# Transposes of P, x and x1 by VectorE block transposes and SBUF-to-SBUF DMAs in a cross-attention and FFN kernel

### What is the reference?

```python
q = layernorm(x) @ Wq.T + bq          # layernorm without gain, eps 1e-5
k = ctx @ Wk.T + bk
v = ctx @ Wv.T + bv
x1 = x + softmax(q @ k.T) @ v         # no scale on the scores
W2 = W + up_aux @ (lora_up @ (lora_down @ down_aux))
out = x1 + layernorm(x1) @ W2.T + b
```

### Which lines change?

The 128 x 128 transposes on TensorE are replaced, but for P and x of the first batch and x1 of the last. ScalarE writes the normalised x, P or normalised x1 to `row`; VectorE transposes each 32 x 32 block of it in one instruction for a tile of 128 x 512, into `p_blocks` or `x_blocks`; and when all four tiles are there, SyncE issues 16 DMAs (`move_blocks`), each of 64 KB between 32 partitions and 32 partitions in runs of 32 f32 (128 bytes), which put the blocks where they belong. They land in the tile of the low part, from which the high part is taken (ScalarE) and subtracted (VectorE for P, GpSimd for x and x1). `x_blocks` serves x and x1 by turns. The transposed x is no longer an input, nor are the statistics sent through DRAM: x is normalised by rows from its own tile, one batch ahead. y is written in place into the x tile. Scores have four banks rather than two. The product order on TensorE is G, the first tile of V, scores, the rest of V, FFN of the batch before, output. The first product that uses a moved operand waits chunk by chunk.

```diff
+    MOVES = NQ * NQ * DMA
...
+        p_blocks = sb("p_blocks", [P, NQ, NT, NT, Q])
+        x_blocks = sb("x_blocks", [P, NQ, NT, NT, Q])
...
+            def move_blocks(blocks, whole, landed):
+
+
+                for a in range(NQ):
+                    for d in range(NQ):
+                        to = full(whole[d * Q:(d + 1) * Q, :, :]).rearrange(
+                            "p c (j a r) -> p (c j) a r", j=NT, a=NQ)[:, :, a, :]
+                        sp.dma_start(to, blocks[a * Q:(a + 1) * Q, d, :, :, :].rearrange("p c j r -> p (c j) r")
+                                     ).then_inc(landed, DMA)
...
+                if not first:
+                    sp.wait_ge(x1_turned, count(b - 1, NT - 1))
+                    move_blocks(x_blocks, x1T_lo, x1T_in)
                 if not last:
-                    ln_to_dram(b + 1, (slot + 1) % 3)
-                for j in range(NT):
-                    if not first:
-
+                    sp.wait_ge(ctx_lo_set, count(b, NT - 1))
+                    load_ctx(b + 1)
+                if not first:
+                    sp.wait_ge(p_turned, count(b - 1, NT - 1))
+                    move_blocks(p_blocks, pT_lo, pT_in)
+                if not last:
+                    sp.wait_ge(g_done, count(b, NT - 1))
+                    sp.wait_ge(xn_turned, count(b, NT - 1))
+                    move_blocks(x_blocks, xnT_lo, xnT_in)
...
+                def hi_of_p(c):
+                    act.wait_ge(pT_in, b * MOVES)
+                    act.activation(pT_hi[:, c, :], full(pT_lo[:, c, :]), ACT.Identity).then_inc(pT_hi_set, 1)
...
+                if not last:
+                    act.wait_ge(ctx_in, (b + 2) * DMA)
+                    for c in range(NT):
+                        hi_of_ctx(b + 1, c)
+                if not first:
+                    for c in range(NT):
+                        hi_of_p(c)
+                if not last:
+                    for c in range(NT):
+                        hi_of_xn(c)
+                norm_of_x1(b, slot, 0, last)
+                norm_of_x1(b, slot, 1, last)
...
+            def lo_of_xn(b, c):
+                pool.wait_ge(xnT_hi_set, count(b, c))
+                pool.tensor_tensor(xnT_lo[:, c, :], full(xnT_lo[:, c, :]), full(xnT_hi[:, c, :]), ALU.subtract
+                                   ).then_inc(xnT_lo_set, 1)
+
+            def lo_of_x1(b, c):
+                pool.wait_ge(x1T_hi_set, count(b, c))
+                pool.tensor_tensor(x1T_lo[:, c, :], full(x1T_lo[:, c, :]), full(x1T_hi[:, c, :]), ALU.subtract
+                                   ).then_inc(x1T_lo_set, 1)
...
+            def turn(blocks, j, source, done):
+                dve.transpose(blocks[:, :, :, j, :], source.rearrange("p (c d r) -> p d c r", d=NQ, r=Q)
+                              ).then_inc(done, 1)
+
+            def turn_p(b, j):
+                dve.wait_ge(p_set, count(b, j))
+                turn(p_blocks, j, row[:, j % 2, :], p_turned)
+
+            def turn_xn(b, j):
+                dve.wait_ge(xn_set, count(b, j))
+                turn(x_blocks, j, row[:, 2 + j % 2, :], xn_turned)
+
+            def turn_x1(b, j):
+                dve.wait_ge(xn1_set, count(b, j))
+                if j == 0:
+
+                    dve.wait_ge(xnT_in, (b + 1) * MOVES)
+                turn(x_blocks, j, row[:, j % 2, :], x1_turned)
...
+                def lo_of_p(c):
+                    dve.wait_ge(pT_hi_set, count(b, c))
+                    lo_of(pT_lo[:, c, :], full(pT_lo[:, c, :]), pT_hi[:, c, :], pT_lo_set)
...
+                    def chunk(c):
+                        if not first:
+                            pe.wait_ge(pT_lo_set, count(b, c))
+                        pe.wait_ge(v_lo_set, count(b, c))
...
+                def x1_chunk(c):
+                    pe.wait_ge(x1T_lo_set, count(b - 1, c))
+
+                for j in range(NT):
+                    g(j)
+                if first:
+                    pe.wait_ge(t_set, 2)
+                    for c in range(NT):
+                        pe.matmul(bank_wf[c][:, :], t2_sb[:, tile(c)], up_sb, start=True, stop=True
+                                  ).then_inc(wf_done, 1)
+                v(0)
+                for j in range(NT):
+                    scores(j)
+                    if first and j >= 2:
+                        first_pT(j - 2)
+                for j in range(1, NT):
+                    v(j)
+                    if first and j < 3:
+                        first_pT(j + 1)
+                if not first:
+                    for j in range(NT):
+                        ffn(b - 1, j, x1_chunk if j == 0 else None)
+                for j in range(NT):
+                    output(j)
```

More of the change, by code:

```diff
@@ L42, in xattn_ffn_kernel @@
     NT = D // P
-    assert S == D == NT * P and B % 3 == 2 and B >= 5
+    NQ = P // Q
+    assert S == D == NT * P and B % 3 == 2 and B >= 5 and NT == NQ
     DDIM, RANK = lora_downT.shape
@@ L137, in xattn_ffn_kernel @@
         bank_gv = [bank("bank_gv0"), bank("bank_gv1")]
-        bank_s = [bank("bank_s0"), bank("bank_s1")]
+        bank_s = [bank(f"bank_s{j}") for j in range(NT)]
         bank_af = [bank("bank_af0"), bank("bank_af1")]
-        bank_t = [bank("bank_t0"), bank("bank_t1")]
         bank_m = bank_gv + bank_af
-        bank_wf = bank_af + bank_t
+        bank_wf = bank_af + bank_s[2:]
         wqk_in = [sem(f"wqk_in{c}") for c in range(NT)]
@@ L150, in xattn_ffn_kernel @@
         zeros_set = sem("zeros_set")
+        warmed = sem("warmed")
         bk_col_in = sem("bk_col_in")
@@ L179, in xattn_ffn_kernel @@
         x_in = [sem(f"x_in{j}") for j in range(NT)]
-        y_out = [sem(f"y_out{k}") for k in range(2)]
+        y_out = sem("y_out")
+        xnT_in = sem("xnT_in")
+        pT_in = sem("pT_in")
+        x1T_in = sem("x1T_in")
         g_done = sem("g_done")
@@ L369, in _, with hi_of_ctx, norm_of_x @@
                 sp.wait_ge(y_set, count(B - 1, j))
-                sp.dma_start(out[B - 1, tile(j), :], y_sb[:, j % 2, :]).then_inc(y_out[j % 2], DMA)
-            for k in range(2):
-                sp.wait_ge(y_out[k], DMA * (1 + B * NT // 2))
+                sp.dma_start(out[B - 1, tile(j), :], x_sb[:, (B - 1) % 3, j, :]).then_inc(y_out, DMA)
+            sp.wait_ge(y_out, DMA * (1 + B * NT))
         @block.scalar
         def _(act):
-            def hi_of_x(b, j):
-                if isinstance(b, int) and b == 0 and j < NT - 1:
-                    act.wait_ge(first_xn_set, j + 1)
-                else:
[L380 to L386, removed]
+            def hi_of_ctx(b, c):
+                act.activation(ctx_hi[:, c, :], ctx_raw[:, c, :], ACT.Identity).then_inc(ctx_hi_set, 1)
+            def norm_of_x(b, slot, j, first=False):
+                if first:
+                    act.wait_ge(offset_set, 1)
+                    to = row[:, j, :]
+                else:
+                    act.wait_ge(offset_set, b + 1)
+                    act.wait_ge(dot_set, count(b, NT - 1))
+                    if j >= 2:
+                        act.wait_ge(xn_turned, count(b - 1, j - 2))
+                    to = row[:, 2 + j % 2, :]
+                act.activation(to, x_sb[:, slot, j, :], ACT.Identity, bias=offset[:, j:j + 1],
+                               scale=rstd[:, j:j + 1]).then_inc(xn_set, 1)
             for e in range(NT):
@@ L398, in _, with first_hi_of_x @@
             act.activation(t1_sb, bank_s[0][0:RANK, :], ACT.Identity).then_inc(t_set, 1)
-            for j in range(NT):
-                hi_of_x(0, j)
+            def first_hi_of_x(j):
+                act.wait_ge(first_xnT_done, j + 1)
+                act.activation(xnT_hi[:, :, tile(j)], spread(bank_s[2 + j % 2]), ACT.Identity
+                               ).then_inc(xnT_hi_set, 1)
+            first_hi_of_x(0)
+            first_hi_of_x(1)
             act.wait_ge(t_done, 2)
             act.activation(t2_sb, bank_s[0][0:UDIM, :], ACT.Identity).then_inc(t_set, 1)
+            first_hi_of_x(2)
+            first_hi_of_x(3)
             for c in range(NT):
@@ L451, in step @@
                 if first:
-                    for j in range(NT):
-                        hi_of_ctx(b, j)
-                else:
-                    hi_of_x1(b - 1, 0)
-                    hi_of_x1(b - 1, 1)
+                    act.wait_ge(ctx_in, DMA)
+                    for c in range(NT):
+                        hi_of_ctx(b, c)
                 hi_of_g(2)
-                if not first:
-                    hi_of_x1(b - 1, 2)
-                    hi_of_x1(b - 1, 3)
                 hi_of_g(3)
-                if not first:
-                    act.wait_ge(s_done, count(b - 1, NT - 1))
-                    for j in range(NT):
-                        hi_of_ctx(b, j)
                 if first:
@@ L489, in of_output @@
-                def of_output(j):
-                    if j >= 2:
-                        norm_of_x1(j - 2)
-                attention_order(of_v, of_scores, of_transposes, of_output)
```

(273 more changed lines are left out.)

498 lines of the change are left out of this document (195 added, 303 removed).

### What did one profiled run look like?

One profiled execution on the slowest core, in us unless ns is written; L12 is line 12 of the kernel. 1 busy time (PEld: TensorE's weight loads), 2 busy tenths in 40 slices (PEclk: granted clock), 3 DMA queues, 4 the chain that ended last, 5 costly groups with the idle time before them and its releaser, 6 DMA issues.

```text
span 1961.2 us, 26370 instructions
## 1 busy us (share of the span) xinstructions
PE 1903.2 (97%) x8796; PEld 1566.8 (80%) x8796; DVE 1380.0 (70%) x2819; ACT 636.5 (32%) x1185; POOL 1075.9 (55%) x936
## 2 busy tenths in 40 slices
PE   7899999999999999999999999999999999999999
PEld 5688878887887888888888878887888888888887
DVE  6777776777677777677767767776777677677764
ACT  4332332323332333333323323233323233333232
POOL 4565446564456564465654465644556644656541
PEclk8999999999999999999999999999999999999999
DMA  7222112222122222122221223221222211222200
GB/s 253 76 76 97 55 65 97 97 76 95 45 76 98 89 84 73 49 95 97 75 99 49 70 98 97 76 96 39 82 97 84 90 57 62 98 97 76 76 17 27
DMA packets 83763, 159.71 MB, mean 81 GB/s; under 512 B 10762, under 2 KB 10762, under 8 KB 83616
## 3 DMA queue, kind: packets, MB, share of 16 engines
q1 hardware_dynamic: 83616, 157.75, 23.7%
HBM read 124.04 MB, written 33.69 MB: 80 GB/s over the span
## 4 chain that ended last, share of the span: by engine, by line
PE 93%; DVE 3%; issue 2%; DMA 1%; ACT 1%; POOL 0%; SPq 0%; DVEq 0%; ACTq 0%; POOLq 0%
PE bank_af L836 12%; PE bank_af L837 12%; PE bank_af L838 12%; PE bank_gv L836 12%; PE bank_gv L838 12%; PE bank_gv L837 11%; PE bank_s L836 6%; PE bank_s L837 6%; PE bank_s L838 6%; PE bank_t L843 6%; DVE xnT_lo L605 1%; DMA ln_rows<-ln_stats 0%; DVE xT_raw L672 0%; DVE xT_raw L668 0%; DMA x_sb<-in_wk 0%
## 5 line engine op out<-in xcount | busy, mean ns | idle before, releaser
L558 POOL TENSOR_TENSOR rstd<-var_eps,minus_half 128x1 f32<-128x1 f32 x128 | 70.3, 549 | 487.0 <-DVE var_eps L760 487.0
L836 PE MATMUL bank_af<-v_hi,rowT_hi 128*128 128x512 f32 x512 | 209.3, 409 | 36.9 <-issue 31.4
L432 ACT ACTIVATE row<-bank_s,shift 128x512 f32<-128x512 f32 x128 | 88.2, 689 | 454.7 <-DVE shift L728 454.7
L536 POOL TENSOR_TENSOR xT_raw<-xT_raw,ln_rows 128x512 f32<-128x512 f32 x125 | 211.1, 1689 | 21.9 <-DMA ln_rows<-ln_stats 21.4
L539 POOL TENSOR_TENSOR xT_raw<-xT_raw,ln_rows 128x512 f32<-128x512 f32 x125 | 217.4, 1739 | 9.8
L836 PE MATMUL bank_gv<-xnT_hi,m_hi 128*128 128x512 f32 x512 | 207.3, 405 | 12.7 <-DVE xnT_lo L605 9.8
L528 POOL TENSOR_TENSOR ln_cols<-var_eps,minus_half 128x4 f32<-128x4 f32 x32 | 33.1, 1033 | 317.6 <-DVE var_eps L619 203.9
L836 PE MATMUL bank_s<-ctx_hi,gT_hi 128*128 128x512 f32 x512 | 202.3, 395 | 0.3 <-ACT row L432 0.3
L837 PE MATMUL bank_af<-v_lo,rowT_hi 128*128 128x512 f32 x512 | 201.0, 393 | 0.0
L838 PE MATMUL bank_gv<-xnT_hi,m_lo 128*128 128x512 f32 x512 | 200.7, 392 | 0.0
L838 PE MATMUL bank_af<-v_hi,rowT_lo 128*128 128x512 f32 x512 | 200.7, 392 | 0.0
(11 more groups left out here) (111 smaller groups left out, 4105.4 us busy)
## 6 DMA issues: line engine op xcount, KB each, us to landing
x_sb<-in_x SPq DMA_DIRECT2D x128, 256.0 KB, 5.9
xT_raw<-in_xT SPq DMA_DIRECT2D x32, 1024.0 KB, 5.2
ctx_raw<-in_ctxT SPq DMA_DIRECT2D x32, 1024.0 KB, 6.0
out<-y_sb SPq DMA_DIRECT2D x128, 256.0 KB, 2.1
ln_rows<-ln_stats SPq DMA_DIRECT2D x32, 512.0 KB, 4.1
x_sb<-in_wq SPq DMA_DIRECT2D x4, 256.0 KB, 5.3
x_sb<-in_wk SPq DMA_DIRECT2D x4, 256.0 KB, 5.8
wkT_raw<-in_wkT SPq DMA_DIRECT2D x1, 1024.0 KB, 10.1
```

The costliest lines, as they stand in the source:

```text
L432: act.activation(row[:, j, :], bank_s[j % 2][:, :], ACT.Exp, bias=shift[:, j:j + 1], accum_out=row_sum[:, j:j + 1]).then_inc(p_set, 1)
L536: pool.tensor_tensor(columns(xT_raw, j), columns(xT_raw, j), ln_row(1), ALU.add).then_inc(centred_set, 1)
L558: pool.tensor_tensor(rstd1[:, j:j + 1], var_eps1[:, j:j + 1], minus_half[:, :], ALU.pow).then_inc(rstd1_set, 1)
L836: pe.matmul(bank_[:, :], l_hi, r_hi, start=(c == 0), stop=False)
```

### How long did it take before?

| | |
|---|---|
| time, median of 3 runs | 1962.09 us (1961.02 to 1963.07) |
| span of the profiled execution | 1961.2 us |
| TensorE matmul busy | 1903.2 us, 97%, 8796 instructions |
| VectorE busy | 1380.0 us, 70% |
| ScalarE busy | 636.5 us, 32% |
| GpSimd busy | 1075.9 us, 55% |
| moved by DMA | 159.71 MB, mean 81 GB/s |

### Did it help?

New time over old: 0.9771, so faster.

The changed kernel takes 1917.21 us (median of 4 runs, 1915.34 to 1919.34) against 1962.43 us for the kernel before (median of 4), a ratio of 0.9771 with a 95% interval of 0.9757 to 0.9785. It is 45 us faster; 112 us were forecast.

What follows compares the result with a forecast made beforehand. TensorE was taken to bound the kernel where the change acts. From 1962 us, 141 us gained (109 transposes, 32 wait) and some 30 us given back to moves made 1850 us, range 1812 to 2180; faster 0.63, same 0.04, slower 0.33.

Steps and rivals of the forecast that it cites:

- What is gained: On TensorE: transposes, 3.5 us a batch, go in 31 of 32 batches (109 us); the output-product wait could hide (32 us).
- 54.5 forecast for the 240 matmuls: On TensorE: a batch's 240 product matmuls, at 0.23 us each, make about 54.5 us of 58.96 us busy.
- its price: On VectorE: twelve added block transposes, put at 0.7 us each.
- its load: VectorE, busy 42.91 of 60 us before, ends near 46 of 55 us, as some work leaves.
- What is given back: Waits for the three block moves of 1 MB fit or cost a microsecond or two a batch, some 30 us.
- The forecast of 8 to 13 us for a move: On the DMA queues: 512 pieces of 128 bytes for each of 16 queues, at 15 to 25 ns a piece.
- The strongest way to a slower kernel: At 35 ns a piece moves take 54 us, DMA queues need 68 us a batch: 2230 us; slower given 0.33.

### Why was the prediction right on the direction and wrong on the size?

**The main cause of the measured outcome.** The change takes the transposes off TensorE and is worth about 131 us, and two thirds of that are lost again because one engine issues the block moves: 16 DMAs at 0.67 us each are 10.7 us a move, and x's move stands behind P's, so the transposed x lands too late for G and for what stands behind it. With the last 6 of x's 16 DMAs issued by ScalarE instead of SyncE, and nothing else changed, the kernel took 1831.15 us rather than 1917.21, against 1962 for the kernel before.

**What is gained: right.** It was argued that TensorE bounds the kernel, that its transposes (3.5 us a batch) and its wait ahead of the output product (1.04 us) lie on the path, and that 141 us could go. With x in time the usual batch takes 54.56 us, against 54.5 forecast for the 240 matmuls, and the kernel is 131 us faster than before; the batches after the loop's branch still take 56.1 us. The 1.04 us wait is gone in every version.

**VectorE: its price right, its load too high.** A block transpose of a 128 x 512 tile was put at 0.7 us; the median is 702 ns in the 248 of x and x1. VectorE was forecast to end near 46 us busy of a batch of 55 us, which is more than before. It is busy 40.66 of 60 us once x is in time, some 37 of 55, and its share of the whole kernel fell from 70% to 62%: more work left it than was counted. So it had room, as was argued, and the forecast time did not hang on this. What it lacks is room for work that comes late: in the changed kernel it stands idle until x1 comes and then has hardly a gap. Doing G's split before the statistics of the next x tile only moved TensorE's wait from G's fourth tile to V's first, 1.48 us for 1.10, and made the kernel 5 us slower.

**What is given back: the step that failed.** A microsecond or two a batch, "some 30 us", was forecast for the waits of the moves; it is 96 us (141 - 45), of which 86 came back when ScalarE issued the last 6 of x's 16 DMAs. The usual batch loses 2.5 us (57.05 - 54.56), and the batch after the loop's branch up to another 2.7 us. The term was mis-sized because a move was priced by its pieces on the DMA queues, 512 at 15 to 25 ns, a size that no row of the kernel before gave, and its issues were put at nothing. Its pieces cost about 12 ns there, less than forecast, and the DMA engines were busy 0.55 of the time while a move was issued. What takes 10.7 us is the issue: with half of the pieces left out of each of x's DMAs an issue took 0.65 us rather than 0.67 and the kernel 1897.07 us; with half of the DMAs left out it took 1829.07 us. The forecast of 8 to 13 us for a move held the 10.7 us by luck, for another reason than the one given. It was known that x's move follows P's; what was not done is add up the two on one engine. In a usual batch of the changed kernel they run from 1060.30, when P is transposed, to 1081.74; the high part of x begins 1.5 us later, at 1083.24, and the splits of its four chunks on GpSimd end at 1090.51, while TensorE came to G at 1087.43.

**The chain behind a late x: not seen.** No wait behind x's own was in the forecast. GpSimd's stream has the first split of x ahead of the `rstd` of x1, so a late x made x1 late, x1 made VectorE late, and VectorE held back the split of G: 41.3 us of TensorE's waits bear G's name and 26.6 us x's. Both fell, to 10.7 and 2.4 us, when half of x's DMAs were left out and nothing was changed for VectorE. A wait is put down to the instruction that came last, and here the larger row names an engine that was itself held up.

**The branch back and the clock: not seen, and small.** After each third batch VectorE stood idle 2.8 us with no releaser; in the kernel before it waited there for G's tile in any case, 2.95 us in such a batch and 2.3 us in the others. Now TensorE waits 2.1 to 2.4 us there, and in seven of nine cases its granted clock was 0.50 (1.2 GHz) for 3.4 us after. With the loop written out both effects are gone, and the kernel took 1908.55 us, 9 us less. What the engine did in the 2.8 us no run shows.

**The strongest way to a slower kernel** was three moves a batch at 35 ns a piece, which fill the DMA queues. At 12 ns they do not: the engines' share is 45.5% in the changed kernel.

Two places of the Trainium skill bear on this. The page "DMA: Bandwidth & Descriptors", section "Issuing engines are not separate DMA queues", says that starting DMAs from several engines saves only the sequencer's time to initiate them, "which is usually small relative to the DMA itself". The trace agrees that this is all it saves, with 0.67 us an issue on either engine, but it is not small here: 0.67 us for a DMA of 64 KB whose median landing is 2.1 us, and 86 us of the kernel. The section "Why small descriptors are slow (HBM only)" of the same page says that SBUF-to-SBUF transfers are spared that penalty. The trace agrees only in part: such pieces did not bound the kernel, but 128 bytes in 12 ns are by estimate 11 bytes a ns on a DMA engine, and the kernel before, with packets of 1.9 KB in 89 ns, moved 21.

### What carries over to other kernels?

Price a transfer that is cut into many DMAs by the issues first, each as long as the issue rows of a like DMA show, in turn on their engine and behind whatever that engine issues before, and only then by its bytes and pieces; an engine with idle time that is allowed to issue can take part of them, as long as the DMA engines are not full. Not tried here: x's move ahead of P's. When an operand comes late, look in each in-order stream for what stands behind its first use, since the wait that ends last may carry the name of something else. Try a cause by making the operand early before reordering the engine that the wait names. And when an edit changes one wait, look at the whole batch, since the wait may only have moved.

### What did the runs show of the hardware?

- Issuing a DMA between 32 and 32 partitions took 0.67 us with 512 pieces of 128 bytes and 0.65 us with 256. The loads and stores of x tiles, 256 KB, took 0.48 to 0.53 us (1.94 and 2.10 us for four) in the same kernel. SyncE and ScalarE issued at 0.67 us each at the same time, with the DMA engines busy 0.91 and 151 GB/s (0.55 and 95 GB/s with SyncE alone).
- A piece of 128 bytes between partitions took a DMA engine about 12 ns.
- In the changed kernel the granted clock fell to 0.50 for 3.4 us in seven of the nine batches in which TensorE had stood idle 2.1 to 2.4 us at once in G; in the two others, after 2.19 and 2.40 us, it stayed at 1.00. With the loop written out there was no such gap, as much idle time in all (59.0 and 57.1 us from 280 to 1800 us), and the clock stayed at 1.00.
